# Query and key bias out of TensorE, first mask in the band constant, near-value products on two column quarters

## The chip, the cores and the metric

The kernel runs on all 8 cores of one Trainium2 chip (trn2). Each core computes 256 of 2,048 tokens on its own; no data pass between cores. The metric is the device time in microseconds (us) of the slowest core. Before the change it is 48.75 us, the median of 3 runs (48.53 to 48.88).

## The reference

Everything is float32. D = 128 channels, 16 heads of 8 channels, 8 experts with 128 inner channels.

```
xn  = layernorm(x)                          # no gain, no bias
h   = layernorm(xn) * ln1_g + ln1_b
q, k, v = split(h @ qkv_w + qkv_b)          # one bias per channel for each
# attention over fixed offsets: 0..32 ("near") and 48, 64, 96, 128, 192 ("far")
score[n, head, d] = q[n] . k[n - d] * 8**-0.5 + pos_bias[d, head]   (-inf where n < d)
flat = softmax(score) weighted sum of v[n - d]
a    = xn + (flat * sigmoid(h @ gate_w + gate_b)) @ out_w + out_b
attn = a + gelu((layernorm(a)*ln2_g + ln2_b) @ fc1 + fc1_b) @ fc2 + fc2_b
# mixture of experts on xn: top 2 of 8 by softmax(xn @ router + b)
moe  = sum over experts of w[n, e] * (((up + 1) * glu(gate)) @ down[e] + down_b[e])
out  = x + attn + moe
```

## The kernel before, in words

Each core holds 256 own tokens and 256 tokens before them (the halo), as four tiles of 128. Every engine has one hand-written list of instructions that it goes through in order; semaphores tie them together. There is no planner.

**Loads.** SyncE's queue (SP, L190 to L204) issues, in this order: own tokens, `wa` (query, key and value weights and per-channel columns), the router's weights, the gate's weights, `cl` (late constants), and then the experts' and feed-forward weights, 13 transfers in all. ScalarE's queue (L352, L353) issues the halo and `ca` (the near band: position bias and closed places, 128 x 256, and a column group of 128 x 32 that closes the first block on core 0). GpSimd issues the one row `row_raw` (query and key bias).

**Front end.** Normalized tokens are transposed on TensorE, scaled into `h_t`, and multiplied into masked queries `qm` and block-diagonal keys `kbd` for the near scores. The keys' and queries' bias comes in here as a per-partition column, which is not touched by the change.

**Far part.** The far scores and far values want keys and values with tokens on partitions. `keys_values(0)` and `keys_values(1)` (L788) compute them into two PSUM banks. There a bias lies along the free axis, so `add_row` (L746, L747) first adds it by a product of `ones` with `bias_row`, which ScalarE (L382) and GpSimd (L261) build from `row_raw` in two float32r parts. ScalarE's `far_evac` (L395 to L398) copies each bank into `kvf` and signals `far_ev`. SP waits for both, then moves rows between partitions by six SBUF to SBUF transfers (L207 to L215, two for each of three offsets, 896 KB in all) that land as `far_shift`. GpSimd's `far_scores(0)` and `far_scores(1)` (L301 to L307) multiply them with `q_tok`; VectorE sums (`far_score_sum`, L630 to L633), takes the maximum `nfar` (L639) and joins it with the near maximum: `nall` (L644), which waits for TensorE's `maxima_to_tokens` (L869 to L876) as well. From `nall` follow the exponentials of the far scores (L462), ScalarE's table load and the experts' activations.

**Near part.** ScalarE writes the band into four PSUM banks (`band_out`), VectorE adds the closed first block to bank 0 (L557, `start_done`), TensorE adds the scores (L813). VectorE takes maxima, subtracts them and transposes; ScalarE takes exponentials in between. `near_values(b)` (L880 to L893) multiplies transposed probabilities with values `vbd`, 64 instructions for two banks, each 32 columns of weights by 36, all of one block s on one quarter of the array's columns before the next block.

**Orders of the work around the change.** TensorE: `keys_values(0)`, `logits`, `keys_values(1)`, scores 0 and 1, `gate_and_q` (gate and `q_tok` with its bias row), scores 2 and 3, `head_values`, expert 0, weights to rows, near values 0 and 1, experts 1 and 2, `maxima_to_tokens`, near values 2 and 3, experts 3 and 4, `open_sum`, experts 5 and 6 (which wait for the activations of experts 0 and 1), transposes of the attention result, expert 7 (L915 to L932). GpSimd: `far_scores(0)`, `far_scores(1)`, `nmax_m` (L331, the near maxima masked for `maxima_to_tokens`), two clips, `far_values(0)`, the eight weighted products (L323). VectorE: near stage up to transpose 2, `far_score_sum(0)`, transpose 3, `far_score_sum(1)`, `nfar`, `nall`.

Of the kernel before, what the change touches and what calls it, by code (L numbers as in the profile page):

```python
# [42 lines left out]
A_BAND, A_START = 0, HG * WINDOW  # L43
N_A = A_START + BLOCK
# [17 lines left out]
def build(nc, x_own, x_halo, xt, first_consts, w_first, w_gate, late_consts, row, router, gate_up, down, down_bias, fc1, fc2, out_w, out, w_rows):  # L62
    fp32, fp32r = mybir.dt.float32, mybir.dt.float32r
    ALU, ACT, AX = mybir.AluOpType, mybir.ActivationFunctionType, mybir.AxisListType

    with ExitStack() as ctx:
# [11 lines left out]
        row_raw = sb("row_raw", [1, 2 * D])  # L78
# [20 lines left out]
        bias_row = sb("bias_row", [40, 2 * D], fp32r)  # L99
        ones = sb("ones", [40, 128], fp32r)  # L100
# [62 lines left out]
        def bank(b, c0=0, c1=512):  # L163
# [13 lines left out]
        names = ("xo_in xh_in wa_in wg_in cl_in warm_done opened band_done start_done kbd_dve kbd_act ca_in row_in wr_in gu_in0 gu_in1 down_in db_in fc1_in fc2_in outw_in xt_in stored "  # L177
                 "dve_chain pool_chain consts_done bias_zero kbd_zero zeroed row_hi bias_done stats_done aggr_done "
                 "sd1_done sd0_done sdh_done inv1_done inv0_done invh_done rs_done z_done xn_done z_tr xn_tr h_own h_halo xnt_done q_ps k_ps qtok_ps logits_ps "
                 "qm_dve qm_act qtok_done gate_tanh gate_done logit_rd logit_sh logit_exp equal_done greater_done logit_sum rank_done w_done sc_ps near_max near_sh "  # L180
# [6 lines left out]
        with nc.Block() as block:  # L187

            @block.sync
            def _(sp):  # L190
                half = EXPERTS // 2
                sp.dma_start(xo[:], x_own).then_inc(S["xo_in"], 16)
                sp.dma_start(wa[:], w_first).then_inc(S["wa_in"], 16)
                sp.dma_start(wr[:], router).then_inc(S["wr_in"], 16)
                sp.dma_start(wg[:], w_gate).then_inc(S["wg_in"], 16)
                sp.dma_start(cl[:], late_consts).then_inc(S["cl_in"], 16)
                sp.dma_start(gu[:, 0:half, :], gate_up[:, 0:half, :]).then_inc(S["gu_in0"], 16)
# [33 lines left out]
            def _(pool):  # L231
# [8 lines left out]
                pool.dma_start(row_raw[:], row).then_inc(S["row_in"], 16)  # L240
                P.memset(bias_row[:].bitcast(fp32), 0.0).then_inc(S["bias_zero"], 1)
                P.memset(ones[:].bitcast(fp32), 1.0)
# [10 lines left out]
                for t in range(OWN_TILES):  # L253
# [5 lines left out]
                pool.wait_ge(S["row_hi"], 1)  # L259
                pool.wait_ge(S["bias_zero"], 1)  # L260
                P.tensor_tensor(bias_row[32:33, :], row_raw[:], bias_row[0:1, :].bitcast(fp32), ALU.subtract  # L261
                                ).then_inc(S["bias_done"], 1)
                pool.wait_ge(S["bias_done"], 1)
# [12 lines left out]
                pool.wait_ge(S["bias_done"], 1)  # L276
# [4 lines left out]
                pool.wait_ge(S["bias_done"], 1)  # L281
# [10 lines left out]
                pool.wait_ge(S["bias_done"], 1)  # L292
# [34 lines left out]
                for t in range(OWN_TILES):  # L327
                    far_scores(t)
# [5 lines left out]
                                ).then_inc(S["nmask_done"], 1)  # L334

# [10 lines left out]
            def _(act):  # L346
# [10 lines left out]
                def band_out(b):  # L357

                    if b < 2:
                        act.wait_ge(S["opened"], b + 1)  # L360
                    else:
                        act.wait_ge(S["far_ev"], b - 1)
                    A.copy(sc[b].rearrange("p s g w -> p s (g w)"), ca[:, A_BAND:A_BAND + HG * WINDOW].unsqueeze(
                        1).to_broadcast([128, SC_BLOCKS, HG * WINDOW])).then_inc(S["band_done"], 1)
# [15 lines left out]
                act.wait_ge(S["bias_zero"], 1)  # L380
                act.wait_ge(S["row_in"], 16)
                A.copy(bias_row[0:1, :], row_raw[:]).then_inc(S["row_hi"], 1)  # L382
# [23 lines left out]
                far_evac(0)  # L406
# [3 lines left out]
                far_evac(1)  # L410
# [30 lines left out]
                def q_out():  # L441
# [3 lines left out]
                          ).then_inc(S["qtok_done"], 1)  # L445
# [39 lines left out]
            def _(dve):  # L485
# [56 lines left out]
                for j in range(J):  # L542
# [500 lines left out]
```

## Time and profile before

The profiled execution took 48.99 us; its slowest core's span, from the first to the last instruction, is 47.1 us, so 1.9 us lie around the span.

| engine, slowest core | busy us | share of the span | instructions |
|---|---|---|---|
| TensorE matmul | 39.8 | 85% | 363 |
| VectorE | 32.0 | 68% | 91 |
| ScalarE | 28.9 | 61% | 62 |
| GpSimd | 26.1 | 55% | 47 |

How to read it: the busy shares are averages over stages with different limits, and a busy TensorE is not one at its peak. Since the slowest core gives the time, the eight cores are read beside each other: the chain of waits names, piece by piece, what the end waited for. PE is TensorE, PEld its weight loads, DVE VectorE, ACT ScalarE, POOL GpSimd, SP SyncE; a q behind an engine's name is its sequencer, issuing a DMA or waiting. L12 is line 12 of the kernel.

### The profile page before, as it was taken

What the parts mean: (1) busy time and instruction counts of PE and PEld (TensorE: products, weight loads), DVE (VectorE), ACT (ScalarE), POOL (GpSimd) and SP (SyncE); (2) the same over time, 40 slices, a digit from 0 to 9 for tenths busy, and PEclk for the clock granted to TensorE, in tenths of its full rate; (3) what the DMA queues carried; (4) which work ended last, traced back from release to release, by engine and by line L of the source; (5) the groups of instructions that cost most, each with busy time, mean ns of one, the idle gap of its engine ahead of it and who ended that gap; (6) DMA issues with size and microseconds to landing.
All of it is one profiled execution on the core that took longest, in us unless ns stands there. A gap on an engine that the chain in (4) does not pass through costs nothing.

```text
span 47.1 us, 1045 instructions; the slowest of 8 cores (44.8 to 47.1 us)
## 1 busy us (share of the span) xinstructions
PE 39.8 (85%) x363; PEld 28.4 (60%) x363; DVE 32.0 (68%) x91; ACT 28.9 (61%) x62; POOL 26.1 (55%) x47
## 2 busy tenths in 40 slices
PE   0999895729999999996899999999999837999900
PEld 0333144319788859692898798678792404889800
DVE  2005974994440499899899789999999999603220
ACT  0560409999907945939962569997798395392000
POOL 1990009289738980309998839980969755340000
PEclk9999999999755899999999999999999999999999
DMA  0399499979995098910000299500000000000011
GB/s 0 50 301 115 121 260 189 153 184 414 406 377 195 12 210 245 270 46 14 0 7 7 70 275 327 230 10 0 0 0 0 7 0 0 0 0 14 0 56 56
DMA packets 3654, 5.44 MB, mean 115 GB/s; under 512 B 560, under 2 KB 2752, under 8 KB 3648
## 3 DMA queue, kind: packets, MB, share of 16 engines
q1 hardware_dynamic: 3184, 5.02, 39.6%
q10 hardware_dynamic: 432, 0.34, 2.5%
q8 instruction: 3, 0.05, 0.4%
q14 instruction: 3, 0.02, 0.2%
q0 software_dynamic: 32, 0.00, 0.0%
HBM read 4.31 MB, written 0.14 MB: 94 GB/s over the span
## 4 chain that ended last, share of the span: by engine, by line
PE 58%; DMA 12%; DVE 9%; ACT 7%; issue 4%; POOL 2%; SPq 1%; ACTq 0%
PE ps L847 14%; DMA wa<-in_w_first 12%; PE ps L813 9%; PE ps L888 8%; PE ps L792 7%; PE ps L951 4%; PE ps L960 4%; ACT vbd L438 3%; DVE th L589 3%; PE ps L860 3%; DVE z L723 2%; PE ps L747 2%; PE ps L830 2%; POOL bias_row L261 2%; PE ps L803 1%
## 5 line engine op out<-in xcount | busy, mean ns | idle before, releaser
L323 POOL TENSOR_TENSOR act_w<-th,w_rep 128x256 f32<-128x256 f32 x8 | 6.2, 786 | 3.7 <-DVE th L589 3.7
L847 PE MATMUL ps<-xn_t,gu 128*128 128x256 f32 x32 | 8.1, 392 | 0.0
L847 PEld LDWEIGHTS ps<-xn_t,gu 128*128 128x128 f32 x32 | 5.7, 189 | 1.0 <-ACT up L430 0.3
L752 PE MATMUL ps<-warm 128*128 128x512 bf16 x12 | 5.0, 587 | 1.2 <-DVE warm L497 1.2
L430 ACT ACTIVATE up<-ps,up_bias 128x256 f32<-128x256 f32 x8 | 3.8, 479 | 2.1 <-PE ps L847 2.1
L860 PE MATMUL ps<-act_w,down_sb 128*128 128x256 f32 x16 | 4.7, 399 | 0.3 <-POOL act_w L323 0.2
L813 PE MATMUL ps<-kbd,qm 128*128 128x256 f32 x16 | 4.6, 436 | 0.0
L563 DVE TENSOR_REDUCE nmax<-ps 128x8 f32<-128x512 f32 x4 | 2.7, 682 | 2.7 <-PE ps L813 2.6
L888 PE MATMUL ps<-vbd,prob_t 128*32 128x36 f32 x128 | 3.9, 199 | 0.5 <-ACT vbd L438 0.5
L589 DVE SCALAR_TENSOR_TENSOR th<-th,up 128x256 f32<-128x256 f32 x8 | 4.1, 546 | 0.1
L888 PEld LDWEIGHTS ps<-vbd,prob_t 128*32 128x32 f32 x128 | 3.7, 112 | 0.8 <-ACT vbd L438 0.8
L813 PEld LDWEIGHTS ps<-kbd,qm 128*128 128x128 f32 x16 | 3.7, 236 | 0.7
L305 POOL TENSOR_TENSOR prod<-q_tok,kvf 128x640 f32<-128x640 f32 x2 | 3.1, 1546 | 1.2 <-DMA kvf<-kvf 1.2
L860 PEld LDWEIGHTS ps<-act_w,down_sb 128*128 128x128 f32 x16 | 2.7, 189 | 1.7 <-POOL act_w L323 1.5
L424 ACT ACTIVATE th<-ps,wa 128x256 f32<-128x256 f32 x8 | 3.6, 477 | 0.0
L752 PEld LDWEIGHTS ps<-warm 128*128 128x128 bf16 x12 | 1.5, 134 | 3.5 <-issue 1.7
L792 PE MATMUL ps<-wa,h_t 128*128 128x256 f32 x8 | 3.2, 540 | 0.0
L419 ACT ACTIVATE prob<-prob 128x512 f32<-128x512 f32 x4 | 2.4, 626 | 1.2 <-DVE prob L568 1.1
L574 DVE STREAM_TRANSPOSE prob_t<-prob 128x512 f32<-128x512 f32 x4 | 2.8, 702 | 0.2 <-ACT prob L419 0.2
L568 DVE TENSOR_TENSOR prob<-ps,nmax 128x512 f32<-128x512 f32 x4 | 2.7, 677 | 0.0
L509 DVE BATCH_NORM_STATS2 stats<-xo 128x6 f32<-128x128 f32 x2 | 0.5, 284 | 2.9 <-DMA xo<-in_x_own 2.9
L338 POOL TENSOR_SCALAR up<-up 128x256 f32<-128x256 f32 x2 | 2.1, 1066 | 0.4 <-ACT up L430 0.4
(143 smaller groups left out, 84.5 us busy)
## 6 DMA issues: line engine op xcount, KB each, us to landing
gu<-in_gate_up SPq DMA_DIRECT2D x2, 512.0 KB, 8.9
w_rep<-w_rows SPq DMA_DIRECT2D x2, 512.0 KB, 5.1
kvf<-kvf SPq DMA_DIRECT2D x3, 192.0 KB, 3.0
down_sb<-in_down SPq DMA_DIRECT2D x1, 512.0 KB, 10.0
fc_sb<-in_fc SPq DMA_DIRECT2D x2, 256.0 KB, 7.2
wa<-in_w_first SPq DMA_DIRECT2D x1, 211.0 KB, 5.8
cl<-in_late_consts SPq DMA_DIRECT2D x1, 196.0 KB, 5.7
xo<-in_x_own SPq DMA_DIRECT2D x1, 192.0 KB, 3.3
```

Of the source, the lines that this page charges most:

```text
L305: P.tensor_tensor(heads_prod[:, t], q_tok[:, t, :].rearrange("p (h d) -> p h d", d=HD).unsqueeze(1).to_broadcast([128, NFAR, HEADS, HD]), ...
L323: P.tensor_tensor(act_w[:, e, :], th[:, e, :], w_rep[:, e, :], ALU.mult).then_inc(S["act_done"], 1)
L424: A.activation(th[:, e, :], bank(B_GU[e % len(B_GU)], 0, OWN), ACT.Gelu_apprx_sigmoid, bias=col(C_GU + 2 * e)).then_inc(S["th_done"], 1)
L430: A.activation(up[:, e, :], bank(B_GU[e % len(B_GU)], OWN, 2 * OWN), ACT.Identity, bias=up_bias[:, e:e + 1]).then_inc(S["u_done"], 1)
L574: V.transpose(prob_t[:, SC_BLOCKS * b:SC_BLOCKS * b + SC_BLOCKS].rearrange("p s g w -> p (s g w)"), prob[:, b, :]).then_inc(S["probt_done" ...
L589: V.scalar_tensor_tensor(out=th[:, e, :], in0=th[:, e, :], scalar=TOP, in1=up[:, e, :], op0=ALU.min, op1=ALU.mult).then_inc(S["gu_act"], 1)
L752: last = E.matmul(bank(b), warm[:, 0:128], warm[:], start=True, stop=True, skip_group_check=True)
L792: last = E.matmul(bank(B_FAR[p], 2 * D * i, 2 * D * i + 2 * D), h_t[:, 128 * k:128 * k + 128], wa[:, D:3 * D], start=False, stop=True, ski ...
L813: last = E.matmul(sc[b][:, i].rearrange("p g w -> p (g w)"), qm[:, s].rearrange("p j r -> p (j r)"), kbd[:, :, BLOCK * s:BLOCK * s + WINDO ...
L847: last = E.matmul(bank(B_GU[e % len(B_GU)], OWN * half, OWN * half + OWN), gu[:, e, INNER * half:INNER * half + INNER], xn_t[:], start=Tru ...
L860: return E.matmul(bank(B_ACC, 0, OWN), down_sb[:, e, :], act_w[:, e, :], start=False, stop=(e == EXPERTS - 1), skip_group_check=True)
L888: last = E.matmul(O_NEAR[32 * g:32 * g + 32, t, VB * hg:VB * hg + VB], prob_t[:, s, hg, BLOCK * half:BLOCK * half + BLOCK], vbd[:, s + hal ...
```

## The change

- `keys_values` and `gate_and_q` lose the product with `ones`; `row_raw`, `bias_row` and `ones` and all that built them on ScalarE and GpSimd go.
- The keys' bias arrives as a broadcast transfer, one 512-byte row to 128 partitions, behind `wa` on SP's queue (`key_row`); the value half of that tile is zero. `far_evac` moves from ScalarE to VectorE, as an addition of that tile, ahead of the routing's first addition.
- The queries' bias arrives in the same way behind `cl` (`query_row`). GpSimd scales it and adds it to `q_tok` ahead of `far_scores(0)`.
- The first block's mask is part of a second copy of the band: `ca` grows from 288 to 512 columns, and VectorE's addition L557 goes.
- TensorE does `logits` after both `keys_values`, and `maxima_to_tokens` after near values 3 instead of ahead of near values 2.
- GpSimd does `nmax_m` between `far_scores(0)` and `far_scores(1)`.
- `near_values` loops over head group and half outside and over the bank's two blocks inside, so that consecutive products write different quarters of the array's columns.

```diff
@@ -40,8 +40,8 @@
 X_ID = OWN_TILES * D
-A_BAND, A_START = 0, HG * WINDOW
-N_A = A_START + BLOCK
+A_FIRST, A_BAND = 0, HG * WINDOW
+N_A = A_BAND + HG * WINDOW
...
@@ -191,9 +191,11 @@
                 sp.dma_start(wa[:], w_first).then_inc(S["wa_in"], 16)
+                sp.dma_start(kv_row[:, 0:D], key_row.to_broadcast([128, D])).then_inc(S["krow_in"], 16)
                 sp.dma_start(wr[:], router).then_inc(S["wr_in"], 16)
                 sp.dma_start(cl[:], late_consts).then_inc(S["cl_in"], 16)
+                sp.dma_start(q_row[:], query_row.to_broadcast([128, D])).then_inc(S["qrow_in"], 16)
                 sp.dma_start(gu[:, 0:half, :], gate_up[:, 0:half, :]).then_inc(S["gu_in0"], 16)
...
@@ -237,9 +239,7 @@
-                pool.dma_start(row_raw[:], row).then_inc(S["row_in"], 16)
-                P.memset(bias_row[:].bitcast(fp32), 0.0).then_inc(S["bias_zero"], 1)
-                P.memset(ones[:].bitcast(fp32), 1.0)
+                P.memset(kv_row[:, D:], 0.0).then_inc(S["row_zero"], 1)
                 P.memset(kbd[:], 0.0).then_inc(S["kbd_zero"], 1)
...
@@ -256,11 +256,6 @@
                 pool.wait_ge(S["xn_done"], OWN_TILES)
-                pool.wait_ge(S["row_hi"], 1)
-                pool.wait_ge(S["bias_zero"], 1)
-                P.tensor_tensor(bias_row[32:33, :], row_raw[:], bias_row[0:1, :].bitcast(fp32), ALU.subtract
-                                ).then_inc(S["bias_done"], 1)
-                pool.wait_ge(S["bias_done"], 1)
                 P.tensor_scalar(gate_bias[:], cb[:, C_BG:C_BG + 1], 0.5, None, ALU.mult)
...
@@ -324,14 +316,19 @@
                 P.tensor_scalar(gate_t[:], gate_t[:], 0.5, 0.5, ALU.mult, ALU.add).then_inc(S["gate_done"], 1)
-                for t in range(OWN_TILES):
-                    far_scores(t)
+                pool.wait_ge(S["qrow_in"], 16)
+                link(P.tensor_scalar(q_row_s[:], q_row[:], SCALE, None, ALU.mult))
+                pool.wait_ge(S["q_copied"], 1)
+                P.tensor_tensor(q_tok[:], q_tok[:], q_row_s[:].unsqueeze(1).to_broadcast([128, OWN_TILES, D]), ALU.add
+                                ).then_inc(S["qtok_done"], 1)
+                far_scores(0)
                                 ).then_inc(S["nmask_done"], 1)
+                far_scores(1)
...
@@ -360,8 +357,10 @@
                         act.wait_ge(S["far_ev"], b - 1)
-                    A.copy(sc[b].rearrange("p s g w -> p s (g w)"), ca[:, A_BAND:A_BAND + HG * WINDOW].unsqueeze(
-                        1).to_broadcast([128, SC_BLOCKS, HG * WINDOW])).then_inc(S["band_done"], 1)
+                    band = ca[:, A_BAND:A_BAND + HG * WINDOW].unsqueeze(1).to_broadcast([128, SC_BLOCKS, HG * WINDOW])
+                    if b == 0:
+                        band = ca[:].rearrange("p (s n) -> p s n", s=SC_BLOCKS)
+                    A.copy(sc[b].rearrange("p s g w -> p s (g w)"), band).then_inc(S["band_done"], 1)
...
@@ -377,9 +376,6 @@
                 A.activation(scratch[:, 1:2], warm[:, 0:1], ACT.Exp)
-                act.wait_ge(S["bias_zero"], 1)
-                act.wait_ge(S["row_in"], 16)
-                A.copy(bias_row[0:1, :], row_raw[:]).then_inc(S["row_hi"], 1)
                 act.wait_ge(S["ca_in"], 16)
...
@@ -392,22 +388,15 @@
-                def far_evac(p):
-                    act.wait_ge(S["far_ps"], p + 1)
-                    A.copy(kvf[:, 8 * p:8 * p + 5:4].rearrange("p s k n -> p s (k n)"),
-                           bank(B_FAR[p]).rearrange("p (s n) -> p s n", s=2)).then_inc(S["far_ev"], 1)
-
                 def q_masked(j):
                 act.wait_ge(S["consts_done"], 1)
-                far_evac(0)
                 q_masked(0)
                 A.activation(logit[:], logit[:], ACT.Exp).then_inc(S["logit_exp"], 1)
-                far_evac(1)
                 q_masked(1)
...
@@ -442,7 +431,7 @@
                     A.mul(q_tok[:], bank(B_GATE, OWN, 2 * OWN).rearrange("p (t n) -> p t n", t=OWN_TILES), SCALE
-                          ).then_inc(S["qtok_done"], 1)
+                          ).then_inc(S["q_copied"], 1)
                     A.activation(gate_t[:], bank(B_GATE, 0, OWN), ACT.Tanh, bias=gate_bias[:], scale=0.5
...
@@ -552,11 +541,16 @@
-                dve.wait_ge(S["ca_in"], 16)
-                dve.wait_ge(S["band_done"], 1)
-                V.tensor_tensor(sc[0][:, 0, :, 0:BLOCK], sc[0][:, 0, :, 0:BLOCK],
-                                ca[:, A_START:A_START + BLOCK].unsqueeze(1).to_broadcast([128, HG, BLOCK]), ALU.add
-                                ).then_inc(S["start_done"], 1)
+                def far_evac(p):
+                    dve.wait_ge(S["far_ps"], p + 1)
+                    V.tensor_tensor(kvf[:, 8 * p:8 * p + 5:4].rearrange("p s k n -> p s (k n)"),
+                                    bank(B_FAR[p]).rearrange("p (s n) -> p s n", s=2),
+                                    kv_row[:].unsqueeze(1).to_broadcast([128, 2, 2 * D]), ALU.add).then_inc(S["far_ev"], 1)
+
+                dve.wait_ge(S["krow_in"], 16)
+                dve.wait_ge(S["row_zero"], 1)
+                far_evac(0)
+                far_evac(1)
...
@@ -786,28 +776,23 @@
-                    add_row(bank(B_FAR[p]).rearrange("p (i n) -> p i n", i=2)[:, :, 0:D], D)
                     for i in range(2):
                         last = E.matmul(bank(B_FAR[p], 2 * D * i, 2 * D * i + 2 * D), h_t[:, 128 * k:128 * k + 128],
-                                        wa[:, D:3 * D], start=False, stop=True, skip_group_check=True)
+                                        wa[:, D:3 * D], start=(i == 0), stop=True, skip_group_check=True)
                     last.then_inc(S["far_ps"], 1)
                     E.matmul(bank(B_GATE, 0, OWN), wg[:], h_t[:, HALO:], start=True, stop=True)
-                    add_row(bank(B_GATE, OWN, 2 * OWN).rearrange("p (t n) -> p t n", t=OWN_TILES), 0)
                     for t in range(OWN_TILES):
                         out_ap = bank(B_GATE, OWN + 128 * t, OWN + 128 * t + 128)
-                        last = E.matmul(out_ap, h_t[:, HALO + 128 * t:HALO + 128 * t + 128], wq, start=False, stop=True,
-                                        skip_group_check=True)
+                        last = E.matmul(out_ap, h_t[:, HALO + 128 * t:HALO + 128 * t + 128], wq, start=True, stop=True)
                     last.then_inc(S["qtok_ps"], 1)
                     pe.wait_ge(S["band_done"], b + 1)
-                    if b == 0:
-                        pe.wait_ge(S["start_done"], 1)
                     for i in range(SC_BLOCKS):
...
@@ -834,7 +819,7 @@
                         pe.wait_ge(S["gu_in0"], 16)
-                        pe.wait_ge(S["qtok_done"], 1)
+                        pe.wait_ge(S["q_copied"], 1)
                         pe.wait_ge(S["gate_tanh"], 1)
...
@@ -881,10 +866,10 @@
                     pe.wait_ge(S["probt_done"], b + 1)
-                    for s in range(SC_BLOCKS * b, SC_BLOCKS * b + SC_BLOCKS):
-                        g, t = s % 4, s // 4
-                        for hg in range(HG):
-                            for half in range(2):
+                    for hg in range(HG):
+                        for half in range(2):
+                            for s in range(SC_BLOCKS * b, SC_BLOCKS * b + SC_BLOCKS):
+                                g, t = s % 4, s // 4
                                 last = E.matmul(O_NEAR[32 * g:32 * g + 32, t, VB * hg:VB * hg + VB],
...
@@ -892,10 +877,9 @@
-                pe.wait_ge(S["bias_done"], 1)
                 keys_values(0)
+                keys_values(1)
                 logits()
-                keys_values(1)
                 pe.wait_ge(S["kbd_dve"], 2)
...
@@ -912,9 +896,9 @@
                 experts_in(2)
-                maxima_to_tokens()
                 near_values(2)
                 near_values(3)
+                maxima_to_tokens()
                 experts_in(3)
...
@@ -1004,8 +988,10 @@
     def first_consts(core):
-        start = np.full((128, BLOCK), 0.0 if core else CLOSED, f32)
-        return np.concatenate([band.reshape(128, -1), start], axis=1)
+        first = band.copy()
+        if core == 0:
+            first[:, :, 0:BLOCK] = CLOSED
+        return np.concatenate([first.reshape(128, -1), band.reshape(128, -1)], axis=1)
```

## Rows read from the trace of the kernel before

**Rows 1.** Spans and granted clock of the cores.
```profile
core 0: 47.1 us, clock 0.964
...
core 3: 46.2 us, clock 1.000
...
core 5: 46.2 us, clock 1.000
core 6: 46.3 us, clock 0.961
```

**Rows 2.** Chain of waits of core 0: start us, us, what.
```profile
9.51 0.72 POOL bias_row L261
...
12.38 2.00 PE ps L792 x4
...
26.63 1.77 PE ps L888 x64
```

**Rows 3.** Timeline of core 0: start us, us, engine, line, what, [idle before, releaser].
```profile
15.03 0.73 SPq L212 DMA_DIRECT2D kvf<-kvf  x1
...
21.17 3.06 POOL L305 TENSOR_TENSOR prod<-q_tok,kvf 128x640 f32<-128x640 f32 x2 [1.22 <-DMA kvf<-kvf]
...
26.77 0.19 DVE L644 TENSOR_TENSOR nall<-ps,nfar 128x32 f32<-128x32 f32 x1 [0.28 <-PE ps L875]
```

**Rows 4.** Chain of waits of core 3.
```profile
13.41 0.73 SPq L212
...
16.82 3.92 DMA kvf<-kvf
...
20.94 1.53 POOL prod L305
...
22.57 0.90 DVE sfar L633
...
24.02 0.47 issue
...
25.89 0.20 DVE nall L644
```

**Rows 5.** Core 3 by windows; last three columns: granted clock, DMA engines' share, GB/s.
```profile
9.00:10.00 1.00, 0.40 (x2) 0.27 (x2) 0.94 (x3) 0.95 (x3) 0.91 (x4) 1.00 0.80 176
10.00:13.00 3.00, 3.00 (x15) 2.62 (x16) 1.85 (x9) 2.48 (x7) 1.97 (x7) 1.00 1.00 384
...
14.00:15.00 1.00, 1.00 (x6) 0.62 (x4) 0.90 (x3) 1.00 (x4) 0.76 (x5) 1.00 0.69 231
15.00:19.00 4.00, 4.00 (x88) 3.29 (x89) 4.00 (x9) 2.82 (x7) 2.25 (x5) 1.00 1.03 222
```

**Rows 6.** Core 0 by windows, the same columns.
```profile
12.00:14.00 2.00, 2.00 (x6) 1.60 (x6) 1.09 (x6) 0.98 (x3) 0.93 (x6) 0.58 1.04 390
...
15.00:16.50 1.50, 1.50 (x7) 1.28 (x6) 0.48 (x1) 1.50 (x6) 1.34 (x5) 0.75 0.06 17
```

**Rows 7.** Timeline of core 3.
```profile
9.74 0.73 DVE L543 TENSOR_SCALAR qm<-ps,wa,q_scale 128x128 f32<-128x128 f32 x2
...
20.78 0.71 DVE L574 STREAM_TRANSPOSE prob_t<-prob 128x512 f32<-128x512 f32 x1
...
23.39 0.70 DVE L574 STREAM_TRANSPOSE prob_t<-prob 128x512 f32<-128x512 f32 x1
...
29.31 1.99 PE L847 MATMUL ps<-xn_t,gu 128*128 128x256 f32 x8
```

**Rows 8.** Groups of GpSimd, slowest core: busy us, mean ns, idle before.
```profile
L331 POOL TENSOR_TENSOR nmax_m<-nmax,wa 128x128 f32<-128x128 f32 x1 | 0.4, 416 | 0.0
```

**Rows 9.** Groups of VectorE, slowest core.
```profile
L568 DVE TENSOR_TENSOR prob<-ps,nmax 128x512 f32<-128x512 f32 x4 | 2.7, 677 | 0.0
```

**Rows 10.** Groups of TensorE, slowest core.
```profile
L888 PE MATMUL ps<-vbd,prob_t 128*32 128x36 f32 x128 | 3.9, 199 | 0.5 <-ACT vbd L438 0.5
...
L830 PE MATMUL ps<-wa,h_t 128*32 128x32 f32 x72 | 0.8, 199 | 0.0
```

More of the change, by code:

```diff
@@ L59, with build @@
 N_L = C_OBR + D
-def build(nc, x_own, x_halo, xt, first_consts, w_first, w_gate, late_consts, row, router, gate_up, down, down_bias, fc1, fc2, out_w, out, w_rows):
-    fp32, fp32r = mybir.dt.float32, mybir.dt.float32r
+def build(nc, x_own, x_halo, xt, first_consts, w_first, w_gate, late_consts, key_row, query_row, router, gate_up, down, down_bias, fc1, fc2, out_w, out, w_rows):
+    fp32 = mybir.dt.float32
     ALU, ACT, AX = mybir.AluOpType, mybir.ActivationFunctionType, mybir.AxisListType
@@ L77, in build @@
         ca = sb("ca", [128, N_A])
-        row_raw = sb("row_raw", [1, 2 * D])
+        kv_row = sb("kv_row", [128, 2 * D])
+        q_row = sb("q_row", [128, D])
+        q_row_s = sb("q_row_s", [128, D])
         wa = sb("wa", [128, 3 * D + N_C])
@@ L98, in build @@
         gate_bias = sb("gate_bias", [128, 1])
-        bias_row = sb("bias_row", [40, 2 * D], fp32r)
-        ones = sb("ones", [40, 128], fp32r)
         stats = sb("stats", [128, TILES, 6])
@@ L175, in build @@
         N_TOK = bank(B_NTOK, 0, OWN_TILES * HEADS).rearrange("p (t n) -> p t n", t=OWN_TILES)
-        names = ("xo_in xh_in wa_in wg_in cl_in warm_done opened band_done start_done kbd_dve kbd_act ca_in row_in wr_in gu_in0 gu_in1 down_in db_in fc1_in fc2_in outw_in xt_in stored "
-                 "dve_chain pool_chain consts_done bias_zero kbd_zero zeroed row_hi bias_done stats_done aggr_done "
+        names = ("xo_in xh_in wa_in wg_in cl_in warm_done opened band_done kbd_dve kbd_act ca_in krow_in qrow_in wr_in gu_in0 gu_in1 down_in db_in fc1_in fc2_in outw_in xt_in stored "
+                 "dve_chain pool_chain consts_done row_zero kbd_zero zeroed stats_done aggr_done "
                  "sd1_done sd0_done sdh_done inv1_done inv0_done invh_done rs_done z_done xn_done z_tr xn_tr h_own h_halo xnt_done q_ps k_ps qtok_ps logits_ps "
-                 "qm_dve qm_act qtok_done gate_tanh gate_done logit_rd logit_sh logit_exp equal_done greater_done logit_sum rank_done w_done sc_ps near_max near_sh "
+                 "qm_dve qm_act q_copied qtok_done gate_tanh gate_done logit_rd logit_sh logit_exp equal_done greater_done logit_sum rank_done w_done sc_ps near_max near_sh "
                  "near_exp nmask_done probt_done v_ps v_done far_ps far_ev far_shift far_bias far_prod sfar_sum sfar_done ntok_ps expo_sh expo_done "
@@ L275, in _ @@
                 pool.wait_ge(S["consts_done"], 2)
-                pool.wait_ge(S["bias_done"], 1)
                 pool.wait_ge(S["cl_in"], 16)
@@ L280, in _ @@
                     1).to_broadcast([128, OWN_TILES, EXPERTS, EXPERTS])
-                pool.wait_ge(S["bias_done"], 1)
                 pool.wait_ge(S["equal_done"], 1)
@@ L291, in _ @@
                 pool.wait_ge(S["xnt_done"], 1)
-                pool.wait_ge(S["bias_done"], 1)
                 P.tensor_tensor(base[:], xt_sb[:], xn_t[:], ALU.add).then_inc(S["base_done"], 1)
@@ L744, in _ @@
                 E = nc.tensor
-                def add_row(out_ap, c0):
-                    E.matmul(out_ap, ones[0:40, :], bias_row[0:40, c0:c0 + D].unsqueeze(1).to_broadcast([40, 2, D]),
-                             start=True, stop=False, skip_group_check=True)
                 def zeros(n, b=2):
@@ L1015 @@
         "w_first": np.concatenate([qkv_w, per_channel, headmask, jmask], axis=1), "w_gate": a["L0_attn_gate_w"],
-        "row": qkv_b[None, 0:2 * D], "router": a["L0_ffn_router_weight"].T,
+        "key_row": qkv_b[None, D:2 * D], "query_row": qkv_b[None, 0:D], "router": a["L0_ffn_router_weight"].T,
         "gate_up": a["L0_ffn_gate_up_proj"].transpose(1, 0, 2),
```

## The prediction

> **What bounds the kernel now.** I read first the spans of all cores, since the slowest gives the time [rows 1]. Core 0 has 47.1 us at a mean clock of 0.964, core 6 has 46.3 at 0.961; cores 3 and 5 never left the full clock and have 46.2. Two things must be looked at, then: what sets core 0, and what sets a core at full clock.
>
> The chain of waits of core 0 [rows 2] runs on TensorE: it waits for GpSimd's `bias_row` until 10.2, goes through keys and values, scores, experts and near values, and reaches `nall` through `maxima_to_tokens` at 26.77 [rows 3]. The reader is to see the 2.00 us for four key and value products and, in the windows, the granted clock of 0.58 between 12 and 14 us [rows 2, 6]: the lower level, 1.2 GHz. TensorE had stood still for 1.2 us shortly before, waiting for the bias.
>
> The chain of core 3 [rows 4] is another one. Here TensorE's lead over `nall` is not used: SP issues six `kvf` transfers from 13.41, the last issue ends at 16.8, they land 3.92 us later at 20.74, and from there GpSimd's two far products, two sums, the maximum and `nall` (25.89) follow without a break but one (0.47). From landing to `nall` it is 5.15 us. From `nall` to the end of the span it is 26.77 to 47.1 in core 0 and 25.89 to 46.2 in core 3: 20.3 in both. So everything hangs on when `nall` starts, and what lies behind it is a fixed 20.3.
>
> Why do the transfers take 3.92 us after the last issue? The windows of core 3 [rows 5]: the DMA engines are full (share 1.00) with weights at 384 GB/s from 10 to 13, have a gap (0.69) from 14 to 15, and are full again (1.03) at 222 GB/s from 15 to 19. 896 KB at 222 GB/s are 4.0 us. The landing is set by what the engines have to do, with a little slack at 14 to 15, more than by the issue. In core 0, where the issue came late (15.03), the engines stood idle at 15 to 16.5 (0.06) [rows 3, 6].
>
> **The change, part by part.**
>
> *No bias products, no `bias_row`.* TensorE no longer waits for GpSimd (up to 1.2 us) nor does three products; keys and values come back to back from about 8.8 in core 3. Gain on TensorE: some 1.5 us. In core 3 it is off the path.
>
> *Bias addition on VectorE.* VectorE is through with the masked queries at 9.74 + 0.73 = 10.47 [rows 7]; two additions of 128 x 512 from PSUM at 0.68 each (the nearest row is `near_shift` [rows 9]) end at 11.8. The routing's first addition stands behind them, 0.3 later than now, but L557 and a wait for scores before the near maxima fall away, so the near stage starts about 0.4 earlier. The first `kvf` issue moves from 13.41 to about 11.9.
>
> *DMA.* Added: 112 KB in `ca`, 64 KB `key_row`, 64 KB `query_row`, with two more issues on SP ahead of the weights. All of it passes the DMA engines ahead of the `kvf` transfers. At best 240 KB at 384 GB/s, 0.6, of which the gap at 14 to 15 takes back 0.3: landing +0.3. At worst 240 KB at the 176 GB/s of 9 to 10 us [rows 5], 1.4. I take 112 KB at 384 (0.3) and 128 KB in 512-byte rows at 222, the rate of the 1 KB rows of `kvf` (0.6), less half of the gap (0.15): +0.7. The earlier issue brings nothing while the engines are behind. By the Trainium skill, DMA: Bandwidth & Descriptors, "Rules for kernel authors", transfers issued from several queues run on the same 16 engines and interleave, so `ca` on ScalarE's queue is not free either; by its variable cost of bytes over 436 GB/s the landing would be 0.55 us later before the gap, an estimate from that page. The trace agrees on the order of size: 384 GB/s.
>
> *Query bias on GpSimd.* A scaling and an addition, about 0.42 + 0.83 by L331's 0.42 for 128 x 128 [rows 8], lie before the landing; GpSimd waits there now (1.22 us even in core 0 [rows 3]). Nothing; without that cover 1.25.
>
> *`nmax_m` between the far products.* +0.42 [rows 8] between landing and `nall`, fully on the path of core 3. Now there are 0.47 us after the second product in which nothing is named [rows 4]; this may shrink by up to 0.42. I take +0.2, bounds 0 and +0.42.
>
> *Near values on two quarters.* 128 products take 3.9 us, 30 ns each; `head_values`, which changes quarter with every instruction, does 72 in 0.8, 12 ns each [rows 10]. With two quarters I take 15 ns, a gain of 1.9 us on TensorE (bounds 0 and 2.3). On core 0's path as it was it would count in full; on core 3's it counts nothing, since transpose 3 (23.39, [rows 7]) stands on VectorE behind the first far sum, and that waits for the landing.
>
> *`maxima_to_tokens` behind near values 3.* Transpose 3 ends at about 24.8, near values 3 and the maxima 0.8 later, 25.6; `nall` needs them at 26.7. Off the path by a microsecond. `logits` last and L557 gone: hidden.
>
> *Sum.* Core 3, and core 5 likewise: 46.2 + 0.7 + 0.2 = 47.1. Core 0: the engines' idle stretch closes (1.4 us), its landing of about 21.1 moves to 20.6 to 21.3, `nall` 5.35 later, and 20.3: 46.3 to 47.0. So the slowest core still has 47.1 and the execution 47.1 + 1.9 = 49.0. The profiled execution was 48.99, that is 0.24 over the median of 48.75, so against the median this is +0.5%. TensorE's gain of some 3 us ends as waiting. Bounds of the sum: +0.3 and +1.8 on 46.2, so 48.4 to 49.9; the upper end needs both bad bounds at once, so 48.4 to 49.6 is this case's own range.
>
> **The rivals.**
>
> *A: the DMA engines swallow the new rows.* Engines idle for 0.2 of 9 to 10 and 0.3 of 14 to 15 [rows 5]; if the bytes lie there and `kvf` starts at once behind the weights, the landing moves to 20.4: 46.2 - 0.3 + 0.2 = 46.1, 48.0 us. Against it: the full share from 10 to 13, which has to move back by whatever comes before. Chance 0.22.
>
> *B: the issue sets the landing, not the load.* Core 0's product started 21.17 - 15.03 = 6.1 us after the first issue with idle engines ahead [rows 3]. If that holds from 11.9, the landing is at 18, and VectorE's near stage, busy until 23.5, sets `nall`: 23.7 + 20.3 = 44.0, 45.9 us. Against it the 7.3 us of core 3 [rows 4]. Chance 0.07.
>
> *C, slower: the clock falls in the new wait.* TensorE now has nothing between near values 2 (about 22.4) and transpose 3 (24.8), then again before expert 5, which waits for an activation until 2.8 after `nall`. Core 0 fell to the lower level after a stand of 1.2 us [rows 2, 6]. Experts 5 and 6 take 1.99 [rows 7] at the full clock, twice that at the lower; they can begin 2.8 behind `nall` where core 3 began them 3.4 behind it (29.31), and the transposes that follow wait for VectorE until 5.9 behind it, so the slack is 1.2 and the cost +0.8; if it reaches expert 7 and the output products, +1.5. It decides from the point where the lower level lasts past `nall` + 4, otherwise it is hidden. 49.8 to 50.5, take 49.9. Cores 3 and 5 kept the full clock throughout [rows 1], though they had to wait for the bias too. By the Trainium skill, TensorE: Matmul & The Clock Gate, "Why this matters for your kernels", idle gaps between bursts send the array back to half rate, which speaks against a change that widens one; the trace shows it in cores 0 and 6. Chance 0.15.
>
> *D, slower: the 512-byte rows are dear.* At 176 GB/s or less, 1.4 or more for the landing and 0.42 for `nmax_m` in full: 48.0, 49.9 us. Chance 0.11.
>
> If the two quarters don't run side by side, `near_values` keeps 30 ns; that costs forecast nothing, as above, and is within it.
>
> **How the numbers follow.** Forecast 0.45, A 0.22, B 0.07, C 0.15, D 0.11. The range leaves out B and the top of C: 47.7 to 50.1. About 1% is what a measurement of this kernel tells from no change, so faster is below 48.26 and slower above 49.24. Faster: B 0.07, A 0.18, of the forecast 0.03: 0.28. Slower: C 0.15, D 0.11, of the forecast 0.07: 0.33. Within: 0.39.
>
> **What would show it.** In the profile after: the chain of most cores passes the `kvf` transfers and both L305; their first issue is near 11.9 and the product starts at 21.4 or so; `nmax_m` stands between the two products; near values take about 2 us in all; TensorE idles over 2 us before near values 3; 20.3 from `nall` to the end. The prediction is wrong if the landing follows the issue, if the end no longer follows `nall` by 20.3, or if `maxima_to_tokens` is what `nall` waits for.

## The result

The changed kernel takes 53.24 us, the median of 4 runs (52.75 to 54.59), beside 48.81 for the kernel before in the same comparison (48.53 to 49.11): a ratio of 1.088, 95% interval 1.071 to 1.104. It is 4.4 us slower. Forecast were 49.0 us and a range up to 50.1. In some executions of any version, of before too, single cores or the cores of one die run longer and often at a lower clock: medians below are over all runs, ratios leave such runs out, and where only one other run was left there is no ratio.

The profiled execution took 54.59 us, the longest of the four. Where one core is read below, it is core 3, unless another is named. The spans and clocks of after, as in [rows 1]:

```profile
core 0: 50.3 us, clock 0.932
...
core 3: 49.2 us, clock 0.931
...
core 6: 52.8 us, clock 0.902
...
die 0 (median of its cores): 50.1 us, clock 0.931
```

Every core is longer than the longest of before, and every clock is under 1. Core 3's chain of waits (start us, us, what), as in [rows 4]:

```profile
4.97 3.78 SPq L201
...
8.79 1.58 SPq L202
...
13.16 0.73 SPq L214
...
16.58 7.19 DMA kvf<-kvf
...
25.42 0.41 POOL nmax_m L327
...
27.44 0.91 DVE sfar L627
...
28.83 0.20 DVE nall L638
```

The six `kvf` issues start at 13.16, not at the 11.9 forecast, since SP is held for 3.78 us in one issue (L201, `down_sb`) and 1.58 in the next (before: 1.50 and 1.38 in the same two). The transfers land 7.19 behind the last issue's start, at 23.77 (before: 20.74). `nmax_m` and the second far product follow, and `nall` starts at 28.83 (before 25.89). The span of 49.2 ends 20.4 after it.

The same core's DMA engines, after and then before (start:end us, length, five engines' busy time, granted clock, DMA share, GB/s):

```profile
4.00:7.00 3.00, 2.11 (x9) 0.74 (x8) 2.71 (x16) 0.82 (x4) 0.92 (x3) 1.00 0.80 189
7.00:10.00 3.00, 2.94 (x16) 2.27 (x15) 2.19 (x6) 2.70 (x5) 2.74 (x9) 1.00 0.24 53
10.00:13.00 3.00, 3.00 (x17) 2.59 (x16) 2.62 (x9) 2.33 (x7) 0.20 (x2) 1.00 0.81 161
...
15.00:19.00 4.00, 3.50 (x87) 2.52 (x87) 3.73 (x9) 3.42 (x9) 1.45 (x4) 1.00 1.05 329
19.00:22.00 3.00, 3.00 (x74) 2.47 (x76) 1.66 (x3) 2.28 (x5) 2.35 (x5) 1.00 1.04 204
22.00:24.00 2.00, 0.50 (x24) 0.41 (x24) 0.00 (x0) 0.47 (x1) 0.07 (x1) 1.00 0.18 50
```

```profile
4.00:7.00 3.00, 2.63 (x10) 1.01 (x10) 2.64 (x16) 1.16 (x5) 0.81 (x3) 1.00 0.81 175
7.00:10.00 3.00, 2.08 (x11) 1.36 (x10) 2.48 (x6) 2.94 (x6) 1.78 (x6) 1.00 0.79 155
```

From 7 to 10 us the engines of after move 53 GB/s at a busy share of 0.24; before it was 155 GB/s at 0.79. Nothing else to do is not the reason: half of `gate_up` was issued at 4.0. All eight cores show the low rate in this stretch, 44 to 71 GB/s, but not the low share: it is 0.22 to 0.37 in four of them and 0.79 to 0.95 in the other four, where the engines are busy with packets that take long. The weights come 3 us late, from 13 to 19, and the `kvf` rows from 19 to 22. Core 6, the slowest, shows which transfers are long under way (KB, us from issue to landing):

```profile
cl<-in_late_consts SPq DMA_DIRECT2D x1, 196.0 KB, 8.5
...
kv_row<-in_key_row SPq DMA_DIRECT2D x1, 64.0 KB, 9.2
...
q_row<-in_query_row SPq DMA_DIRECT2D x1, 64.0 KB, 12.4
```

The 64 KB of `q_row` take 12.4 us.

### The profile page after: what moved, and what is told of

It reads as the page before. It is cut to its first block, busy times and chain, and to the rows that moved or that the text cites. A ratio compares the mean times of both kernels' runs of the same rounds, so it can differ in the third digit from the quotient of the medians.

```text
span 52.8 us, 1035 instructions; the slowest of 8 cores (49.2 to 52.8 us)
## 1 busy us (share of the span) xinstructions
PE 39.6 (75%) x360; PEld 28.1 (53%) x360; DVE 33.0 (62%) x92; ACT 27.6 (52%) x59; POOL 25.5 (48%) x46
## 4 chain that ended last, share of the span: by engine, by line
SPq 33%; PE 27%; DMA 16%; DVE 11%; issue 3%; POOL 3%; ACT 2%; POOLq 0%; DVEq 0%
DMA kvf<-kvf 16%; PE ps L832 12%; SPq L201 9%; SPq L202 4%; SPq L214 4%; PE ps L935 4%; PE ps L944 3%; POOL prod L297 3%; DVE th L583 3%; PE ps L845 2%; SPq L216 2%; PE ps L873 2%; DVE z L717 2%; DVE sfar L627 2%; SPq L203 2%
## 5 line engine op out<-in xcount | busy, mean ns | idle before, releaser
L832 PE MATMUL ps<-xn_t,gu 128*128 128x256 f32 x32 | 9.9, 456 | 0.0
L873 PE MATMUL ps<-vbd,prob_t 128*32 128x36 f32 x128 | 3.2, 214 | 6.8 <-DVE prob_t L568 4.8
L832 PEld LDWEIGHTS ps<-xn_t,gu 128*128 128x128 f32 x32 | 6.8, 225 | 1.4 <-issue 0.3
L873 PEld LDWEIGHTS ps<-vbd,prob_t 128*32 128x32 f32 x128 | 2.8, 124 | 7.6 <-DVE prob_t L568 4.9
L627 DVE TENSOR_REDUCE sfar<-prod 128x80 f32<-128x720 f32 x2 | 1.8, 903 | 7.2 <-POOL prod L297 7.2
L798 PE MATMUL ps<-kbd,qm 128*128 128x256 f32 x16 | 3.9, 389 | 0.1
L798 PEld LDWEIGHTS ps<-kbd,qm 128*128 128x128 f32 x16 | 2.9, 190 | 0.6 <-issue 0.3
L285 POOL TENSOR_TENSOR base<-xt_sb,xn_t 128x256 f32<-128x256 f32 x1 | 0.7, 727 | 4.3 <-DMA xt_sb<-in_xt 4.3
```

The costliest lines, as they stand in the source:

```text
L627: V.tensor_reduce(sfar[:, t], prod[:, t], AX.X, ALU.add).then_inc(S["sfar_sum"], 1)
L798: last = E.matmul(sc[b][:, i].rearrange("p g w -> p (g w)"), qm[:, s].rearrange("p j r -> p (j r)"), kbd[:, :, BLOCK * s:BLOCK * s + WINDO ...
L832: last = E.matmul(bank(B_GU[e % len(B_GU)], OWN * half, OWN * half + OWN), gu[:, e, INNER * half:INNER * half + INNER], xn_t[:], start=Tru ...
L873: last = E.matmul(O_NEAR[32 * g:32 * g + 32, t, VB * hg:VB * hg + VB], prob_t[:, s, hg, BLOCK * half:BLOCK * half + BLOCK], vbd[:, s + hal ...
```

## The experiments

Times are medians, each taken beside the kernel before in the same comparison (before: 48.81 us in that of the result, 48.4 to 48.7 in the others). F0 is the start of the first far product, that is the landing with 0.1 to 0.2 us on top, as the median over the eight cores of the profiled execution; `nall` likewise.

| kernel | us (runs) | lowest to highest | ratio, 95% interval | F0 | `nall` | span less `nall` |
|---|---|---|---|---|---|---|
| before | 48.81 (4) | 48.53 to 49.11 | | 20.24 | 25.66 | 20.3 |
| after | 53.24 (4) | 52.75 to 54.59 | 1.088 (1.071 to 1.104) | 24.92 | 29.83 | 20.3 |
| e1, before + two broadcasts | 53.58 (6) | 52.30 to 55.35 | | 24.16 | 29.12 | 20.6 |
| e8, before + one broadcast | 51.97 (5) | 51.79 to 53.63 | | 23.09 | 28.64 | 20.4 |
| e13, before + two, at the end of the loads | 51.57 (5) | 49.07 to 52.08 | | 21.29 | 26.25 | 20.4 |
| e14, before + two, own rows | 49.46 (4) | 49.04 to 49.69 | 1.023 (1.013 to 1.033) | 21.06 | 26.14 | 20.4 |
| e2, after, own rows | 50.36 (4) | 49.87 to 52.15 | 1.032 (1.019 to 1.046) | 21.72 | 26.65 | 20.3 |
| e3, after, rows in `cl` | 51.01 (4) | 50.22 to 51.25 | | 21.85 | 26.77 | 20.3 |
| e4, after, small `ca` | 53.74 (4) | 52.72 to 54.73 | 1.095 (1.079 to 1.112) | 24.47 | 29.54 | 20.3 |
| e5, rows in `cl`, small `ca` | 48.88 (10) | 48.32 to 50.85 | 1.015 (1.009 to 1.020) | 20.87 | 25.80 | 20.3 |
| e12, no rows, large `ca` | 49.28 (4) | 48.88 to 49.55 | 1.014 (1.005 to 1.023) | 20.50 | 25.43 | 20.3 |
| e6, no rows, small `ca` | 48.17 (10) | 47.74 to 48.84 | 0.999 (0.992 to 1.006) | 20.48 | 25.41 | 20.3 |
| e7, no keys' bias | 48.43 (10) | 47.98 to 49.04 | 1.000 (0.994 to 1.006) | 20.77 | 25.33 | 20.5 |
| e9, e7 and weights behind `kvf` | 47.54 (6) | 46.79 to 48.53 | 0.971 (0.962 to 0.979) | 18.17 | 23.75 | 20.6 |
| e10, before, weights behind `kvf` | 50.12 (5) | 48.97 to 52.32 | 1.013 (1.003 to 1.023) | 19.73 | 24.72 | 20.7 |
| e11, after, weights behind `kvf` | 51.19 (4) | 48.60 to 52.18 | | 19.41 | 24.34 | 20.5 |

**e1, the two broadcasts alone on the kernel before.**

```diff
 sp.dma_start(wa[:], w_first)
+sp.dma_start(k_unread[:], key_row.to_broadcast([128, D]))
 ...
 sp.dma_start(cl[:], late_consts)
+sp.dma_start(q_unread[:], query_row.to_broadcast([128, D]))
```

> The kernel before, with only the two broadcast row transfers added at the places that the change gives them (behind wa and behind cl on SP's queue), into tiles that no engine reads. Theory S (many partitions that read one and the same 512-byte row of HBM are dear for all transfers in flight): most of the 4.4 us comes with these two alone, 51.5 to 53 us, the kvf rows land at 23 to 26. Theory N (any 256 small packets ahead of the weights cost so much): the same here. Theory B (it is the 240 KB together, the band's 112 KB as well): about half, 50 to 51 us. If the loss sits in the new orders on TensorE, GpSimd and VectorE: 49 us.

53.58 us: the whole loss, a little over the 51.5 to 53 expected by theories S and N, with nothing of the new orders in the kernel. The transfers of core 3 of e1 (KB, us from issue to landing; `gu`, the experts' weights, in its two halves):

```profile
gu<-in_gate_up SPq DMA_DIRECT2D x2, 512.0 KB, 10.4
...
k_unread<-in_key_row SPq DMA_DIRECT2D x1, 64.0 KB, 7.6
...
q_unread<-in_query_row SPq DMA_DIRECT2D x1, 64.0 KB, 7.7
```

Its engines by stage, with the columns as above:

```profile
4.00:7.00 3.00, 2.50 (x10) 1.07 (x8) 2.32 (x15) 0.71 (x4) 0.15 (x1) 1.00 0.42 41
```

From 4 to 7 us 41 GB/s, where before moved 175.

**e2, own rows for each partition in the kernel after.**

```diff
-sp.dma_start(kv_row[:, 0:D], key_row.to_broadcast([128, D]))
+sp.dma_start(kv_row[:, 0:D], key_row)          # in HBM [128, D], 128 equal rows
 ... the same for query_row
```

> The kernel after, with both rows laid out 128 times in HBM, so that each partition reads a 512-byte row of its own: same packets, same bytes, same places in the queue. Theory S: the loss goes, 48.5 to 49.5 us, q_row lands about 6 us behind its issue instead of 7 to 12. Theory N and theory B: no difference to the kernel after, 52.5 to 53.5 us.

50.36 us, 2.9 less than after, at the same packets, bytes and places, and `q_row` lands 4.8 to 6.7 us behind its issue (after: 7.4 to 12.4). That speaks for theory S; but 49.5 was its upper end, so the bytes cost more than I had priced. Core 3's chain of waits in e2:

```profile
11.77 0.73 SPq L214
...
15.28 6.93 DMA kvf<-kvf
...
27.28 0.20 DVE nall L638
```

The first issue is now at 11.77, as forecast (11.9), and the landing still at 22.2.

**e3, the rows as columns of `cl`.**

```diff
-sp.dma_start(cl[:], late_consts)               # and two row transfers
+sp.dma_start(cl[:, 0:N_L], late_consts)        # N_L larger by 2 * D, no row transfers
```

> The kernel after, with both rows as 256 further columns of cl, so no transfers of their own, the same bytes. Theory S and theory N: the loss goes, 48.5 to 49.5 us (my own sum of the prediction for its bytes, 49.0). Theory B: 52 to 53 us.

51.01 us: between the theories. The broadcasts are gone and 2.5 us of loss remain at the median (1.7 in the fastest run); none of the theories had that number. The landing is where e2 has it (F0 21.85 and 21.72), so rows of 512 bytes in transfers of their own are no dearer than the same bytes as columns of `cl`.

**e4, the mask as before.**

```diff
-    first[:, :, 0:BLOCK] = CLOSED              # second copy of the band, ca 256 KB
+V.tensor_tensor(sc[0][:, 0, :, 0:BLOCK], ..., ca[:, A_START:A_START + BLOCK]..., ALU.add)   # ca 144 KB
```

> The kernel after, with the first mask as before the change: ca is 144 KB again and VectorE adds the mask (L557 of before). Theory S and theory N: nearly as slow as after, 52.5 to 53.5 us, at most 0.3 less for 112 KB. Theory B: about 2 us less, 51 us.

53.74 us: no less, and the interval of its ratio (1.079 to 1.112) overlaps that of after (1.071 to 1.104). As long as the broadcasts are there, the 112 KB don't show.

**e5, e12 and e6: the bytes without broadcasts.** e5 is e3 with e4's edit; e12 and e6 leave the far biases out and load no row at all, and e6 has e4's edit too:

```diff
-sp.dma_start(kv_row[:, 0:D], ...)
-sp.dma_start(q_row[:], ...)
+P.memset(q_row[:], 0.0); P.memset(kv_row[:], 0.0)
```

> The kernel after with both rows as further columns of cl and the mask as before the change, so ca is 144 KB again: 128 KB added instead of 240. Theory W (what is left with the rows in cl is the plain weight of the added bytes ahead of the kvf transfers): 0.3 to 0.9 us less than with the large ca, 50.1 to 50.7 us, the landing earlier by as much. Theory O (what is left is the new orders or the earlier kvf issues): no difference, 51.0 us.

> The kernel after with the mask as before and with the biases of keys and queries in the far part left out (both tiles are zeroed in SBUF instead of loaded, the additions stay): no byte is added, all orders are the new ones. Theory W: the landing is no later than before, 19.5 to 20.7 us, and the time 48.0 to 48.8 us. Theory O: 50 us or more.

> The kernel after with the far biases of keys and queries left out (tiles zeroed in SBUF, no row loaded) and the large ca: only the 112 KB of the mask are added. Theory W by bytes: 0.3 us over the same kernel with the small ca (48.17), 48.5 us. If ca is dear by itself, as the step from 48.88 to 51.01 with the rows in cl suggests: 49.5 to 50.3 us.

e5 takes 48.88 us, 2.1 less than e3, which is far more than theory W's 0.3 to 0.9: W had the direction and not the size, and theory O's 51.0 falls. e12 takes 49.28, between its two expectations. From e6 with 48.17 us, 128 KB in `cl` add 0.7 and 112 KB in `ca` add 1.1. Both together add 2.8 at the median of e3, but 3.2% in the ratio of e2, against 1.5% and 1.4% for the two parts, so it isn't shown that together they cost more than their sum. And e6, within theory W, with no bytes added, all new orders and the earlier issue, is just as fast as before. The chain of waits of its core 3:

```profile
12.33 0.75 SPq L212
...
15.78 4.63 DMA kvf<-kvf
...
25.50 0.20 DVE nall L640
```

The first issue is 1.1 earlier than in [rows 4], and the landing (20.4) 0.3.

**e7, a candidate without the keys' bias.** The bias adds the same q.b to all scores of a token and head, so it falls out of the softmax; it is taken out of near and far scores alike. `far_evac` on VectorE, the near values on two quarters and `logits` behind `keys_values` come from the change.

```diff
-    add_row(bank(B_FAR[p])..., D)
-A.activation(kbd[rows, hg, :], ..., bias=cb[rows, C_BK:C_BK + 1])
+A.copy(kbd[rows, hg, :], ...)
-pe.wait_ge(S["bias_done"], 1)                  # now only ahead of the query row's product
```

> A candidate: the kernel before without the keys' bias in near and far scores alike (it adds the same q.b to every score of a token and head, so the softmax takes it out), hence no wait of keys_values for bias_row and no transfer; the queries' bias row stays a product; far_evac on VectorE, near values on two quarters, all other orders as before. Theory W: the landing no longer moves down with bytes, TensorE's wait is gone, 47.5 to 48.3 us. If the earlier kvf issue costs by itself (theory O): 49 us or more.

48.43 us, ratio 1.000: a miss, just over its range, half a microsecond over its middle. TensorE's wait for `bias_row` is gone and the issue is at 11.8, but the landing does not follow: 20.77.

**e8, one broadcast.** e1 without the query row.

> The kernel before with only the key row's broadcast transfer added, unread. Theory S (the one source row is dear in itself): half of the loss of both rows, 50.5 to 51.5 us. If it takes both to fill the queue: under 49.5 us.

51.97 us: more than half of the loss with one row (3.5 of 5.1 us); a little over its range. Cores 3 and 5 of the profiled execution show next to nothing of it (F0 20.97 and 20.87), the other six start the product at 22.6 to 24.7.

**e9, e10, e11: less ahead of the `kvf` transfers.** The same edit on e7, before and after:

```diff
 sp.dma_start(gu[:, 0:half, :], ...)
-sp.dma_start(gu[:, half:, :], ...)  and down, down_bias
 sp.dma_start(xt_sb[:], xt)
-sp.dma_start(outw ...), fc1, fc2
 sp.wait_ge(S["far_ev"], 2)
 ... the six kvf transfers
+all of these
```

> The candidate without keys' bias (near and far), with the second half of gate_up, down, down_bias, out_w, fc1 and fc2 issued by SP behind the six kvf transfers instead of ahead of them; 1.6 MB less stand before the kvf rows. Theory W (the landing is set by what the DMA engines have ahead of it): it moves from about 20.6 to 18 us, where VectorE's near stage takes over, and the time to 46 to 47 us. If the landing is set by something else (the row moves themselves): 48.4 us as without the move.

47.54 us, ratio 0.971: faster than both kernels, though 0.5 over its range. The timeline of its core 3 (start us, us, engine, line, what):

```profile
11.92 0.74 SPq L206 DMA_DIRECT2D kvf<-kvf  x1
...
18.24 3.07 POOL L306 TENSOR_TENSOR prod<-q_tok,kvf 128x640 f32<-128x640 f32 x2 [0.80 <-DMA kvf<-kvf]
...
19.09 0.64 DVE L563 TENSOR_REDUCE nmax<-ps 128x8 f32<-128x512 f32 x1
...
21.78 0.70 DVE L574 STREAM_TRANSPOSE prob_t<-prob 128x512 f32<-128x512 f32 x1
22.40 0.86 DVE L633 TENSOR_REDUCE sfar<-prod 128x80 f32<-128x720 f32 x1
...
23.76 0.19 DVE L644 TENSOR_TENSOR nall<-ps,nfar 128x32 f32<-128x32 f32 x1
```

The product starts 6.3 us behind the first issue, where e7's came about 9 behind it. GpSimd waits 0.80 for it, and VectorE's last near maximum at 19.09 is later than the landing. Both far products are done at 21.31, and the second far sum (22.40) comes only behind the last transpose (21.78): the near stage is now the bound, and that is why the last 2.6 us of the landing bring 1.6 in `nall`.

> The kernel before with only that move of the weight loads behind the kvf transfers. Theory W: landing about 19 to 19.5 us (issue at 13.4 plus 6.1), but nall then waits for TensorE's maxima at 24.5 or later: 47.3 to 48 us. Otherwise 48.5 us.

50.12 us, ratio 1.013: a miss. The engines of core 2 stand still until 14 and then move only the rows (columns as above):

```profile
13.00:14.00 1.00, 1.00 (x6) 0.87 (x5) 0.76 (x2) 1.00 (x4) 0.83 (x3) 1.00 0.00 0
...
15.00:16.00 1.00, 1.00 (x8) 0.92 (x8) 1.00 (x3) 0.59 (x3) 1.00 (x3) 1.00 0.98 252
```

Since the issue comes at 13.0 to 13.7 here, it sets the landing by itself (6.1 behind it, F0 19.0), so the move gains 0.5 at the median. In core 5 of that execution the product started at 22.9; why is not settled. The loads behind now end late, and the span behind `nall` grows from 20.3 to 20.7 (in one core of e11, where the small transfer `w_rows` takes 6.8 us among them, to 22.3). The move pays only with the early issue of e7.

> The kernel after with only that move. Theory W with S: the two broadcast rows still hold the engines for about 4 us, but only half of gate_up stands between them and the kvf rows, so 48.5 to 50 us instead of 53.2. If the broadcast rows delay the landing whatever stands behind them: 52 us or more.

51.19 us, between its two expectations, with runs from 48.60 to 52.18 and a median F0 of 19.41 in the profiled execution, which was the fastest. e7 with the same edit (e9) has 18.17 and 47.54 us, so something still costs; e11 also carries the 112 KB of the mask, and how much of the difference is the broadcasts' was not told apart. With 1.6 MB more ahead of the `kvf` rows F0 is 24.92.

**e13 and e14, the broadcasts' place and their source.** Both are e1 with one edit: both transfers behind `fc2`, or equal rows in HBM, one for each partition.

> The kernel before with the two broadcast row transfers added, unread, as the last of SP's loads, behind fc2, and still ahead of the kvf transfers. If their cost is that they hold the DMA engines for some 4 us whenever they run: 52 to 53 us, as at the front. If they cost because they slow the small loads of the start, which run at 120 to 250 GB/s anyway, and SP's issue behind them: 49 to 50.5 us.

> The kernel before with the same two transfers added, unread, at the places of the change, but each partition reads a 512-byte row of its own. Theory S (the one source row is what is dear): 48.9 to 49.8 us, against 53.6 with the one row. If 256 more small packets at the front of the old kernel are dear in themselves: 52 us or more.

e14 takes 49.46 us, within theory S, where e1 takes 53.58: on the old kernel too the one source row brings four fifths of the loss (4.1 of 5.1 us). The transfers of core 3 of e14, to be read beside e1's:

```profile
gu<-in_gate_up SPq DMA_DIRECT2D x2, 512.0 KB, 8.4
...
k_unread<-in_key_row SPq DMA_DIRECT2D x1, 64.0 KB, 5.2
...
q_unread<-in_query_row SPq DMA_DIRECT2D x1, 64.0 KB, 5.5
```

e13 takes 51.57 at the median, between its two expectations, but its runs lie from 49.07 to 52.08. The fastest is 0.7 over before, and in the profiled execution (49.94) F0 is 1.05 later at the median and 22.79 in one core. So the place at the front is the dear one by F0 (24.16 in e1); what two broadcasts cost behind the weights is not settled.

## Why the prediction was wrong

**The step that failed** is the term of the DMA part, "I take 112 KB at 384 and 128 KB in 512-byte rows at 222 ... +0.7", with its upper end of 1.4. Measured: +3.0 in core 3, +4.7 at the median of the cores. Two things were mis-sized in it. The smaller: 240 KB of ordinary rows (e2, e3) put the landing 1.5 to 1.6 us later and the time up by 1.9 and 2.5 us; a rate read from a stage in which the engines stream 4 KB rows did not price rows of 0.5 to 2.5 KB at the front. Whether it is the rows' size or their place there was not told apart. The larger: a transfer in which 128 partitions read one 512-byte row of HBM was priced by its bytes. e1 beside e14 and after beside e2 show 4.1 and 2.9 us for that alone. No row of before showed such a transfer at 512 bytes; the one broadcast there, `w_rep`, repeats rows of 4 KB. For an operation that no row had, the upper end should have been far higher. None of the three signs that the prediction named for being wrong came: the path stood, and one transfer on it was mispriced.

**A second step failed through it:** I let SP's two further issues cost nothing. SP stood 3.78 us in L201, so the `kvf` issue came at 13.16 instead of 11.9. In e2, where rows are distinct, SP stood 1.34 us there and the issue came at 11.77. How much of the late landing is the late issue and how much the full engines was not told apart.

**Rival D** ("the 512-byte rows are dear", 49.9 us, chance 0.11) named the right transfers with another mechanism. The 512-byte rows of e2 land no later than the same bytes in `cl` (e3), so their size is not what is dear; that 128 partitions share one source row is, and no rival had that. The measured 53.24 lies outside the range of all cases.

**Rival A** falls with e5 and e12: the engines swallow neither the rows nor the band's copy. **Rival B** holds only with little ahead: e6 and e7 have the issue 1 to 1.6 us earlier and the landing at most 0.3 earlier in core 3; in e9, with 1.6 MB less ahead, the product starts 6.0 to 6.6 us behind the issue, near the 6.1 of [rows 3].

**Rival C** came true in the clock and not in the time. Transpose 3 stood behind the first far sum, as forecast, and TensorE waited (2.79 us in core 3); core 3 of after then:

```profile
24.00:27.00 3.00, 0.36 (x22) 0.24 (x15) 1.43 (x2) 0.00 (x0) 3.00 (x3) 0.60 0.83 250
27.00:30.00 3.00, 2.85 (x52) 2.54 (x53) 2.41 (x8) 0.46 (x2) 2.46 (x3) 0.50 0.28 108
```

In the first 3 us TensorE works for 0.36 and waits for the rest; the granted clock falls there to a mean of 0.60 and is 0.50, the lower level of 1.2 GHz, in the second, where the near values, maxima and experts 3 and 4 run. By the Trainium skill, TensorE: Matmul & The Clock Gate, "Why this matters for your kernels", such gaps bring the half rate; the trace agrees. The length of the gap alone does not decide it here: in before the same wait of 0.86 us for the bias left core 5 at a clock of 1.000 and core 6 at 0.961. In after the lower clock cost nothing, since those products had slack, and from `nall` to the end it is 20.3 in the medians of before, after, e2, e3, e4, e5, e6 and e12, whether the clock was 1.0 or 0.93. One core of e4, at a mean clock of 0.900, had 21.9: there two experts on its chain took 3.7 us each for eight products, against 1.99 in [rows 7] for such eight, and the 1.6 us that this cost are about the rival's larger price of 1.5.

**What held.** The chain from the landing over `nall` to a fixed 20.3. `nmax_m` between the far products was taken at +0.2 with 0 as its lower end; it was 0 (4.91 from F0 to `nall` in after, 5.01 before), because the 0.47 in which nothing was named went. It is not free, though: e7, which has `nmax_m` behind both products, has 4.56. The near values on two quarters were taken at 15 ns. The timeline of core 3 of e2, which has the same orders (start us, us, engine, line, what):

```profile
18.66 1.14 PE L873 MATMUL ps<-vbd,prob_t 128*32 128x36 f32 x64 [0.49 <-ACT vbd L427]
...
22.36 1.54 POOL L297 TENSOR_TENSOR prod<-q_tok,kvf 128x640 f32<-128x640 f32 x1 [2.41 <-DMA kvf<-kvf]
...
23.86 0.41 POOL L327 TENSOR_TENSOR nmax_m<-nmax,wa 128x128 f32<-128x128 f32 x1
...
24.23 1.54 POOL L297 TENSOR_TENSOR prod<-q_tok,kvf 128x640 f32<-128x640 f32 x1
...
25.89 0.90 DVE L627 TENSOR_REDUCE sfar<-prod 128x80 f32<-128x720 f32 x1 [0.35 <-POOL prod L297]
```

64 products in 1.14 us are 18 ns each, against 30 in [rows 10]. All 128 take 2.6 us in core 3 of e6 at the full clock (before: 3.9), so the gain is 1.3 us, within its bounds and short of the 1.9 taken. As forecast it was worth nothing: e6 has all of it and a ratio of 0.999. On GpSimd `nmax_m` follows the first product without a gap, and the second sum (L627) starts at 25.89, 0.1 behind the second product's end (24.23 + 1.54), without the 0.47 of [rows 4].

**Where the expected gain of the edit went,** then: with the loads taken out (e6) the gain on TensorE ends as waiting for the landing, which the DMA engines set. That part of the prediction is shown by e6, e7 and e9.

## What to carry to other kernels

Before giving a bias, mask or constant to a transfer, ask what stands behind it in the DMA queue: if the path waits for a later transfer there, bytes added at the front are on the path too, however small they are beside the rest. Don't fill 128 partitions from one short row of HBM while other loads are in flight; lay the row out once per partition, or put it beside other constants. And when a wait is removed and the end does not move, look for the transfer that lands last and take bytes from ahead of it: a loads' move that brought nothing on the old kernel gave 3% once the issue was early.

## What the runs showed of the hardware

- Transfers of 64 KB in 512-byte rows, all read from one row of HBM, pulled down everything in flight, with all 8 cores loading: 44 to 71 GB/s from 7 to 10 us in the eight cores of after (before: 155 to 205, e2: 173 to 205), and 27 to 123 GB/s from 4 to 7 us in those of e1 (before: 129 to 198, e14: 166 to 215). The engines' busy share there went from 0.22 to 0.95. One such transfer cost 3.5 us at the median, two 5.1, and 1.0 of that is left with rows of their own. Whether the memory or the engines stall, and whether a core alone would see it, was not told apart.
- Ordinary bytes added at the front cost 1.5% for 128 KB (e5), 1.4% for 112 KB (e12) and 3.2% for both (e2). An issue on SP's queue took 0.4 us at the start and up to 3.78 us (after, core 3) while earlier transfers were still under way.
- Products with 32 weight columns took 30 ns each when all products of a block stayed on one quarter of the array's columns (before, 64 in 1.9 to 2.0 us), 18 ns when two quarters alternated (e2, 64 in 1.14 us) and 12 ns when four did (before, 72 in 0.83 us).
